# Self-attention scores as dense products over masked spread keys, value products two batch entries a step, and start-up loads in stages

**Trace summary.** The page is one execution under the profiler, slowest core; times in us unless marked ns, Lnnn a source line. Parts: engine busy times, 40 slices in busy tenths (PEclk is TensorE's granted clock), DMA queues, the critical chain, the costliest instruction groups (busy, mean ns, idle before and its releaser), DMA issues.

```text
span 1142.9 us, 34921 instructions
## 1 busy us (share of the span) xinstructions
PE 1083.9 (95%) x13032; PEld 908.6 (80%) x13032; DVE 838.9 (73%) x2865; ACT 725.8 (64%) x2305; POOL 511.4 (45%) x712
## 2 busy tenths in 40 slices
PE   7798899999999999999999999999999999999898
PEld 5477787788877978887878878788788788887698
DVE  4455977687878866867868688686878757877785
ACT  6682478765676495667575775747657766556742
POOL 5386234435654345355444445354453354343430
PEclk9897999999999999999999999999999999999999
DMA  9520000000010000010000001010000000000000
GB/s 291 193 60 18 2 2 2 25 17 15 20 57 2 5 23 6 21 41 23 22 5 20 5 23 41 13 31 4 23 2 22 2 5 2 5 1 2 2 2 8
DMA packets 17748, 30.33 MB, mean 27 GB/s; under 512 B 2216, under 2 KB 14640, under 8 KB 16944
## 3 DMA queue, kind: packets, MB, share of 16 engines
q1 hardware_dynamic: 15280, 27.06, 7.8%
q10 hardware_dynamic: 2304, 1.05, 0.3%
HBM read 27.05 MB, written 1.05 MB: 25 GB/s over the span
## 4 chain that ended last, share of the span: by engine, by line
PE 61%; DVE 20%; ACT 9%; issue 5%; POOL 4%; DMA 2%; SPq 0%; DVEq 0%; ACTq 0%; POOLq 0%
PE bank L999 12%; PE bank L991 11%; PE bank L878 7%; PE bank L871 5%; PE bank L890 4%; PE bank L845 3%; PE bank L838 3%; PE bank L957 3%; ACT P L1039 3%; PE bank L976 2%; ACT PT L1050 2%; DVE P L1329 2%; DVE P L1319 2%; DMA maskb<-mask_in 2%; DVE xs L1339 2%
## 5 line engine op out<-in xcount | busy, mean ns | idle before, releaser
L991 PE MATMUL bank<-xnT,w 128*128 128x128 f32 x2048 | 259.4, 279 | 5.1 <-DVE P L1322 2.6
L991 PEld LDWEIGHTS bank<-xnT,w 128*128 128x128 f32 x2048 | 242.1, 193 | 11.7 <-issue 3.8
L1050 ACT COPY PT<-bank 128x512 f32<-128x512 f32 x256 | 149.9, 592 | 30.9 <-PE bank L878 29.1
L878 PE MATMUL bank<-cst,P 128*128 128x128 f32 x1024 | 153.8, 279 | 10.7 <-DVE nmax L1187 8.4
L878 PEld LDWEIGHTS bank<-cst,P 128*128 128x128 f32 x1024 | 114.3, 142 | 34.6 <-issue 14.5
L1042 ACT ACTIVATE P<-bank,nmax 128x257 f32<-128x257 f32 x256 | 123.2, 491 | 27.5 <-DVE nmax L1191 26.8
L1039 ACT ACTIVATE P<-P,nmax 128x257 f32<-128x257 f32 x256 | 131.7, 517 | 13.7 <-DVE nmax L1187 13.1
L999 PE MATMUL bank<-w2b,P 128*128 128x128 f32 x1024 | 130.8, 278 | 0.0
L1187 DVE CUSTOM_DVE_ANT_0 P<-bank,maskb,mscale 128x257 f32<-128x257 f32 x256 | 114.0, 481 | 20.9 <-PE bank L871 20.6
L999 PEld LDWEIGHTS bank<-w2b,P 128*128 128x128 f32 x1024 | 121.0, 192 | 5.7 <-issue 4.5
L1191 DVE TENSOR_REDUCE nmax<-bank 128x1 f32<-128x257 f32 x256 | 96.5, 413 | 39.1 <-PE bank L871 38.8
(11 more groups left out here) (133 smaller groups left out, 2198.4 us busy)
## 6 DMA issues: line engine op xcount, KB each, us to landing
ctxT<-ctx_in SPq DMA_DIRECT2D x16, 514.0 KB, 3.7
maskb<-mask_in SPq DMA_DIRECT2D x64, 128.5 KB, 2.8
w<-w_in SPq DMA_DIRECT2D x2, 2048.0 KB, 17.9
w2b<-w2b_in SPq DMA_DIRECT2D x1, 2048.0 KB, 26.1
wsq<-wsq_in SPq DMA_DIRECT2D x1, 1032.0 KB
xin<-x_in SPq DMA_DIRECT2D x16, 64.0 KB, 1.9
w2a<-w2a_in SPq DMA_DIRECT2D x1, 1024.0 KB, 17.2
out<-xs ACTq DMA_DIRECT2D x16, 64.0 KB, 1.5
```

The costliest lines, as they stand in the source:

```text
L878: ins = nc.tensor.transpose(ps[:, k * 128:k * 128 + 128], P[s][:, 2 * m + k // 2, (k % 2) * 128:(k % 2) * 128 + 128], ident)
L991: ins = nc.tensor.matmul(ps[:, k * 128:k * 128 + 128], wt[:, m, k * 128:k * 128 + 128], xnT[s][:, :], start=True, stop=True)
L1050: nc.scalar.copy(PT[:, place, m % 2 * 512:m % 2 * 512 + 512], ps[:, :]).then_inc(pt_done[s], 1)
```

**Starting point.**

| what | value |
| --- | --- |
| runs before, us | 1142.59, 1146.88, 1146.70 (median 1146.7) |
| profiled execution, us | 1144.7 |
| its span, us | 1142.9 |
| mean granted TensorE clock | 0.988 |
| busy: PE, weight loads, DVE | 1083.9, 908.6, 838.9 us |
| busy: ACT, POOL | 725.8, 511.4 us |
| bytes moved by DMA | 30.33 MB |
| chain that ended last, by engine | PE 61%, DVE 20%, ACT 9%, issue 5%, POOL 4%, DMA 2% |

**Task.**

```
# layer 0 self attention
std_logits = jnp.einsum('bhid,bhjd->bhij', q, k) * dh ** (-0.5)
lines_h = jnp.transpose(plucker_lines(p1, p2), (0, 2, 1, 3))
Jlines = lines_h @ _J6.T
plucker_bias = jnp.einsum('bhic,bhjc->bhij', lines_h, Jlines)
logits = std_logits + plucker_bias * plucker_scale[None, :, None, None]
# layer 1 self attention
w = jnp.einsum('bhqd,bhkd->bhqk', q, k) / dk
# cross attention, both layers
attn = jax.nn.softmax(scores, axis=-1)
ctx = jnp.einsum('bhqk,bhkd->bhqd', attn, v)
```

**Change tried.**

1. **Dense self scores.** The keys are spread: `KS` holds for each entry four copies of its 32 keys, and copy g is zero outside band g (ACT's scale is the column `quad[:, g]`, the bias `kbias`, that column times the key bias). One dense product for each entry then gives all 4 bands' scores in one bank. Layer 0 does the same with `LK`. The step's tiled products (32 and 16) become dense ones (8 and 4); it takes one bank for four; DVE takes it with one 128 x 512 operation. ACT does four activations for each of `KS` (new step `kself`) and `LK`, where it did one. POOL makes `kbias` once, with two operations of 128 x 4, ahead of its first memsets.
2. **pv in pairs.** One step for two entries: 64 steps of 16 products. It waits for four copies, and frees two places; `PT` has 5 places for 3.
3. **Loads in stages.** The order of the DMAs at the start stays, but SP waits between them for earlier ones to land.
4. The planner's costs follow, and its weights (`STICK`, `EAGER`, `REACH`, `LAG`, all of `BONUS` and `WHEN`) are other numbers, so that all four orders are new.

```diff
-PTS = 3
+PTS = 5
+PAIRS = GB // 2
-TILED = {"scores": 1, "sscore": 1, "pv": 2, "vself": 2, "spv": 3}
+TILED = {"scores": 1, "pv": 2, "vself": 2, "spv": 3}
...
-FIRST = {("kproj", PE): (4.8, 9.7, 13.6), ("ln", DVE): (5.2, 10.0, 13.9), ("xpb", POOL): (5.2, 10.0, 13.9),
-         ("mask", POOL): (7.9, 11.8, 19.5), ("bo", PE): (20.5,), ("up", PE): (30.0, 30.0, 30.0)}
+FIRST = {("kproj", PE): (5.8, 9.5, 13.0), ("ln", DVE): (5.8, 9.5, 13.0), ("xpb", POOL): (5.8, 9.5, 13.0),
+         ("mask", POOL): (9.5, 13.0, 20.0), ("bo", PE): (18.0,), ("up", PE): (32.0, 32.0, 32.0)}
...
+            load_ctx(0, 0)
+            load_x(0, 0)
+            sp.dma_start(cst[:, :], const_d).then_inc(constants_in, 16)
+
+            sp.wait_ge(ctx_in[0], 16)
+            load_mask(0, 0)
+            load_ctx(0, 1)
+            load_x(0, 1)
+            sp.wait_ge(mask_in[0], 64)
+            load_mask(0, 1)
+            load_ctx(0, 2)
+            load_x(0, 2)
+            sp.wait_ge(ctx_in[1], 16)
+            for dst, src in ((wsq[:, WFIRST:WSQ], wsq_d[:, WFIRST:WSQ]), (rows_in, brow_d[:, 0:512]),
+                             (router[:, :], brow_d[:, 512:520]), (b2[:, :], b2_d)):
+                sp.dma_start(dst, src).then_inc(others_in, 16)
+            sp.wait_ge(mask_in[1], 64)
+            load_mask(0, 2)
+            sp.wait_ge(others_in, 16 * OTHER_LOADS)
+            for dst, src in ((w13[:, :, :], w13_d), (w2a[:, :, :, :], w2a_d)):
+                sp.dma_start(dst, src).then_inc(experts0_in, 16)
+            sp.wait_ge(experts0_in, 16 * EXPERT_LOADS)
+            for dst, src in ((w1[:, :, :], w1_d), (w2b[:, :, :, :], w2b_d)):
+                sp.dma_start(dst, src).then_inc(experts1_in, 16)
...
+            for l in range(2):
+                nc.gpsimd.tensor_tensor(kbias[:, l, :], c("quad"), bc(f"sk{l}").broadcast_to((128, NGR)),
+                                        ALU.mult).then_inc(jscaled_done, 1)
...
-                    pe.wait_ge(pt_done[s], at(i, l, U // 2, 2 * m + 2))
+                    pe.wait_ge(pt_done[s], at(i, l, U // 2, 4 * m + 4))
...
-                    for k in range(2):
-                        for g in range(NGR):
+                    for b in (2 * m, 2 * m + 1):
+                        for k in range(2):
+                            for g in range(NGR):
...
-                    for g in range(NGR):
-                        wait_empty(pe, i, step, g)
-                    factors = ([(BQ[s], qs[s][:, 128:256])] if l else
-                               [(BQ[s], qs[s][:, 128:256]), (LQ[s][:, :, :, :], LK[s])])
+                    factors = [(BQ[s], KS[s])] if l else [(BQ[s], KS[s]), (LQ[s], LK[s])]
                     for b in range(GB):
                         for n, (queries, keys) in enumerate(factors):
-                            for g in range(NGR):
-                                rows, p = slice(32 * g, 32 * g + 32), g
-                                ins = nc.tensor.matmul(bank[bank_of[step, i, p]][:, 32 * b:32 * b + 32], queries[rows, b, :, :],
-                                                       keys[rows, 32 * b:32 * b + 32], start=(n == 0),
-                                                       stop=(n == len(factors) - 1), tile_position=(32 * g, 0))
+                            ins = nc.tensor.matmul(ps[:, 128 * b:128 * b + 128], queries[:, b, :, :], keys[:, b, :, :],
+                                                   start=(n == 0), stop=(n == len(factors) - 1))
...
-                    nc.scalar.activation(qs[s][:, 128:256], ps[:, 128:256], ACT.Identity,
-                                         bias=bc(f"sk{l}")).then_inc(q_done[s], 1)
+                elif kind == "kself":
+
+                    if i == 0:
+                        act.wait_ge(jscaled_done, 3)
+                    ps = bank[bank_of[("qk", s, l, 0), i, 0]]
+                    for g in range(NGR):
+                        ins = nc.scalar.activation(KS[s][:, :, g, :], ps[:, 128:256].rearrange("p (b k) -> p b k", b=GB),
+                                                   ACT.Identity, bias=kbias[:, l, g:g + 1],
+                                                   scale=c("quad")[:, g:g + 1])
+                    ins.then_inc(q_done[s], 1)
...
-                    nc.scalar.copy(LK[s], ps[:, 0:128]).then_inc(lines_act[s], 1)
+                    for g in range(NGR):
+                        ins = nc.scalar.activation(LK[s][:, :, g, :], ps[:, 0:128].rearrange("p (b k) -> p b k", b=GB),
+                                                   ACT.Copy, scale=c("quad")[:, g:g + 1])
+                    ins.then_inc(lines_act[s], 1)
...
-                    for g in range(NGR):
-
-                        wait_full(dve, i, step, g)
-                        nc.vector.tensor_tensor(by_place[:, :, g, :],
-                                                bank[bank_of[step, i, g]][:, 0:128].rearrange("p (b k) -> p b k", b=GB),
-                                                c("tril" if l else "causal0").unsqueeze(1).broadcast_to((128, GB, S)),
-                                                ALU.mult if l else ALU.add).then_inc(soft[s], 1)
+                    wait_full(dve, i, step)
+                    nc.vector.tensor_tensor(sS[s][:, :, :], ps[:, :].rearrange("p (u k) -> p u k", u=U),
+                                            c("tril" if l else "causal0").unsqueeze(1).broadcast_to((128, U, S)),
+                                            ALU.mult if l else ALU.add).then_inc(soft[s], 1)
```

More of the change, by code:

```diff
@@ L96, in step_parts @@
     }[kind]
[L99 removed]
+BANKS = {"scores": NGR, "pv": 1, "spv": 1}
 FILLS = ("bo", "kproj", "vproj", "kvtail", "lnT", "qproj", "scores", "ptrans", "tailV", "rT", "oproj", "qk", "vself",
@@ L165, in group_tasks @@
                 add("qk", l, 0, ("lnT", l, 1, VACT))
+                add("kself", l, 0, ("qk", l, 0, VACT))
                 add("vself", l, 0, ("lnT", l, 1, VACT))
@@ L172, in group_tasks @@
                     add("jlines", 0, 0, ("linesT", 0, 0, VACT))
-                add("sscore", l, 0, ("qk", l, 0, POOL),
+                add("sscore", l, 0, ("qk", l, 0, POOL), ("kself", l, 0, VACT),
                     *([] if l else [("linesT", 0, 0, POOL), ("jlines", 0, 0, VACT)]))
@@ L282, in list_schedule @@
         free[pick_e] = t
-        if gives[x] >= 0:
-            place_free[places[gives[x]]] = t + 0.2
+        if gives[x]:
+            for y in gives[x]:
+                place_free[places[y]] = t + 0.2
         if t > last:
@@ L336, in problem @@
         elif kind in FILLS and e == {"route": VACT, "tailV": VACT, "up": step_parts("up", l, m)[-1][0]}.get(kind, [
-                x for x, _ in step_parts(kind, l, m)[1:] if x in (DVE, VACT)][0] if kind not in ("scores", "pv", "spv", "rT") else 9):
+                x for x, _ in step_parts(kind, l, m)[1:] if x in (DVE, VACT)][0] if kind not in ("scores", "pv", "spv", "rT", "qk") else 9):
             frees[q] = number[s, (kind, l, m, PE), i]
+        elif kind == "kself":
+            frees[q] = number[s, ("qk", l, 0, PE), i]
         elif kind == "tailV" and e == DVE:
@@ L343, in problem @@
     takes = [kind == "ptrans" and m % 2 == 0 and e == VACT for s, (kind, l, m, e), i in names]
-    gives = [number[s, ("ptrans", l, 2 * m, VACT), i] if kind == "pv" else -1 for s, (kind, l, m, e), i in names]
+    gives = [[number[s, ("ptrans", l, 4 * m + w, VACT), i] for w in (0, 2)] if kind == "pv" else [] for s, (kind, l, m, e), i in names]
     since = [FIRST[kind, e][s] if i + l + m == 0 and (kind, e) in FIRST else BEGIN for s, (kind, l, m, e), i in names]
@@ L395, in build_order @@
     return orders, banks, place_of, [(what, g) for _, g, what in sorted(loads)]
[L398 to L430, removed]
-         ("tailV", 1, POOL): 309.42, ("up", 0, PE): -4.36, ("up", 0, DVE): -146.21, ("up", 0, VACT): -61.36,
-         ("up", 1, PE): -19.92, ("up", 1, DVE): 829.73, ("up", 1, VACT): 290.54, ("vproj", 0, PE): -346.28,
-         ("vproj", 0, VACT): 206.78, ("vproj", 1, PE): -152.56, ("vproj", 1, VACT): -95.05, ("vself", 0, PE): 29.27,
-         ("vself", 0, VACT): 291.57, ("vself", 1, PE): -125.12, ("vself", 1, VACT): -506.54, ("wT", 1, PE): -59.3,
-         ("wT", 1, VACT): 342.9, ("wb2", 1, PE): 456.33, ("wb2", 1, DVE): 65.4, ("xpb", 0, POOL): 396.57,
-         ("xpb", 1, POOL): -843.62}
@@ L528, in perceiver @@
         xnT = each("xnT", [128, D])
-        qs = each("qs", [128, 256])
+        qs = each("qs", [128, 128])
         spread = each("spread", [128, 512])
@@ L548, in perceiver @@
         LQ = [over_weights(s, 5, 128, GB, J, S) for s in range(STREAMS)]
-        LK = [over_weights(s, 6, 128, GB, 128)[:, 0, :] for s in range(STREAMS)]
+        LK = [over_weights(s, 6, 128, GB, NGR, S) for s in range(STREAMS)]
+        KS = [over_weights(s, 7, 128, GB, NGR, S) for s in range(STREAMS)]
+        kbias = sb("kbias", [128, 2, NGR])
         th = [[over_weights(s, 4 + e // 2, 128, 2, 256)[:, e % 2, :] for e in range(TH)] for s in range(STREAMS)]
```

105 lines of the change are left out of this document (66 added, 39 removed).

**Forecast.** PE's own work was taken to bound the kernel (busy 1083.9 of 1142.9 us), including unseen changes between dense and tiled steps. 1144.7 - 10.4 - 5.3 - 2 + 2 = 1129 us, range 1113 to 1145 us for 8 in 10.

**Effect.** The edit saved 1.1% of the run time.

The changed kernel takes 1133.1 us (median of 4, 1131.1 to 1134.0) against 1145.9 us (median of 4) before: the ratio is 0.989, 95% interval 0.988 to 0.991, so 12.8 us less. The forecast was 1129 us. The profiled execution took 1133.2 us, its span 1131.3.

What follows compares the result with a forecast made beforehand.

Steps and rivals of the forecast that it cites:

- The changes of form: On PE, fewer switches between dense and tiled steps: -10.4 us from pv in pairs, -5.3 us from dense self scores.
- The stages: Start-up loads with waits on SP: DMA engines idle at a wait, +2 us, bounds -8.4 and +8.
- New orders: All engines' lists replanned and three banks freed per score step: -2 us, a perfect middle order at most 24.9 us.
- ACT's time: Extra activations for KS and LK, 38 us more on ACT, taken as hidden by PE's work: 0 on the path.
- C: Rival: PE waits for weights or keys through the pairs' four copies and kself, 1140 us; chance 0.18.
- D: Rival: ACT late in each group's chain before the scores and in ptrans copies, so slower, 1152 us; chance 0.11.
- Rival B: PE's 8.4 us stall at 41 us goes as well, through the new planner weights: 1117 us; chance 0.22.

Runs made afterwards that it cites:

- e3: Changed kernel with one dense one-column product of zeros put into the middle of each of the 64 pv steps: 1155.9 us, ratio 1.008.
- e4: Changed kernel with the same 64 dense one-column products placed at the end of transpose steps, where PE is dense already: 1140.2 us, ratio 0.995.
- e1: Changed kernel with the start-up loads issued as before the change, with no waits between them: 1126.0 us, ratio 0.983.
- e6: Kernel before with the staged start-up loads alone, in its own orders: 1151.4 us, ratio 1.004.
- e10: Changed kernel with the planner's weights of the kernel before, orders planned anew with them: 1234.6 us, ratio 1.077.
- e11: Kernel before with the changed kernel's planner weights alone; steps, costs and loads stay: 1200.5 us, ratio 1.046.
- e9: Changed kernel with only the first of the four activations of kself and of jlines, other bands left unwritten: 1129.7 us, ratio 0.986.
- e5: Kernel before, in its own orders and banks, with the dense self scores alone: 1165.6 us, ratio 1.017.
- e7: Changed kernel with the four activations of kself and of jlines done twice, the second time into an unread tile: 1177.0 us, ratio 1.027.
- e2: Changed kernel, stages kept, with w1 and w2b issued only behind the mask of group 3: 1119.1 us, ratio 0.977.
- e8: Changed kernel with no waits between the first loads and w1 and w2b issued only behind the mask of group 3: 1118.6 us, ratio 0.975.

**Why the prediction was right, and where it was not.**

The mechanism and the sign were right, and the time lay 4 us above the forecast: 5 us from the stages, 2 us back from the remainder below, and 1.2 us because the forecast started from the profiled execution of 1144.7 us and the median beside the changed kernel was 1145.9.

- **The changes of form** (terms -10.4 and -5.3, sum -15.7) came out as -15.3 us of PE busy time. e3 and e4 show the price by itself, 0.25 us for two changes against 0.21. The two terms were not run apart in an order planned for each, so how much of the gain is the pairs' and how much the dense scores' is not shown. That dense and tiled products do equal work holds: 1.78 us for the step, forecast 1.79. That forecast set aside the up to 4x that the Trainium skill (TensorEngine Tiling (Array Packing), Theoretical Speedup) gives for a small dimension of 32. Here it has no share: four 32-row products of 32 columns take 0.22 us, as long as one dense product of 128.
- **The stages** were the term that was mis-sized: +2 us in the prediction, 7 us by e1 and 5.6 by e6, near its bound of 8. The sign and the place were right. The step that failed is "I estimate 2 us lost there": it counted only the idle time at the wait for `w13` and `w2a`, and held their landing at 30.6. In fact `w2a` was issued at 23.84 instead of 13.41, because SP had also waited for the small loads (5.5 us in its list of waits), and it landed at 34.9. What stood behind moved with it: the mask, forecast at 45.5 us, was there at 52.3, and the gap forecast as about 10 us before 52 was 11.5 us before 57.4.
- **New orders**, -2 us, are what remains: 12.8 - 15.7 + 7 leaves about -4 us, a remainder that no run shows by itself. That this was so small was not shown by the rows, though; here the forecast had luck. The prediction bounded a worse order by the 24.9 us of idle time in the middle. e10 and e11 show 55 to 101 us for a list that doesn't fit. A bound from the idle time of a tuned order says nothing about an untuned one; by e10 the range held only because the new numbers suit the new steps.
- **ACT's time** was costed at 38 us; the engine's busy time rose by 42.4. The groups of `kself` and `jlines` alone are 67.5 us for 16.5, 51 more, since `kself` takes 1.62 us for a step instead of 1.14; operations of different lines overlap in ACT's rows, so the engine's total rose by less. It was taken as hidden, and e9 confirms that for this order, all but 3.5 us. The reason given, that PE has other streams' work, is not enough: the same time is not hidden where it isn't planned (e5, e7). The mechanism of rivals C and D is real: in e7 the time grew by 77% of what ACT was given. By e5 and e9 it is the new order that kept it away here, and not the slack of ACT; the prediction gave no reason for that.
- **Rival B** (the stall goes) did not come about; e2 shows it worth 14 us, near the 12.4 of the prediction. A change of SP's list brings it, not the weights.

The version of e2 or e8, 1119 us, beats both kernels, 2.3 to 2.5% below the one before.

**What to carry to other kernels.**

On PE, count the borders between dense and tiled steps and price them from start to start in the timeline; no list of waits shows them, and a dense product that wastes three quarters of the array can cost no more than the tiled ones and save the changes. Whether that pays depends on who prepares its operands: alone, in the old order, it lost 20 us (e5). In a kernel whose engines work fixed lists, don't count time added to an engine that is two thirds busy as hidden: it was here with lists laid anew around it, and was not without. In a queue served in order of issue, look at what stands in front of the first small transfer that somebody waits for: moving two large loads behind it was worth 7 us in the kernel before and 14 in the changed one, where the whole change gave 13.

**What the runs showed of the hardware that was not expected.**

Four activations of 128 x 128 with scale and bias from columns take 1.62 us, four with a scale column alone 1.14 us (one: 0.49 and 0.39 us). A tiled step with a one-column dense product in it pays more than the product: 0.31 us for 0.15, and the half ahead of it is longer as well. And the half clock comes within the stall and outlasts it: in the changed kernel the stretch after it runs at 0.50.

```profile
45.90:57.40 11.50, 0.03 (x1) 0.06 (x1) 1.33 (x2) 1.17 (x5) 4.87 (x3) 0.62 0.49 129
57.40:62.40 5.00, 5.00 (x32) 3.47 (x36) 3.19 (x15) 2.74 (x8) 1.22 (x3) 0.50 0.10 30
```

The first line is the stall (PE busy for 0.03 of 11.5 us), the second the 5 us behind it, where PE is busy throughout at 1.2 GHz. So a stall of 11.5 us costs some 2.5 us more, which makes e2's 14 us. In the profile of e2 PE's idle time is 11.6 us less (51.1 for 62.7), and its busy time 5.0 us less (1063.6 for 1068.6); half of the latter is this half clock, and the rest is not accounted for, in an execution that was 2.5 us below e2's median.
